# Two slot buffers, re-ordered seam loads and weight splits, and filler matmuls in a gated cross-attention and mixture-of-experts kernel

### Which function is being tuned?

```python
# x: (16,128,256); ctx: (16,128,256); weights of 8 experts: ew1 (8,256,1024), ew2 (8,1024,256)
def xattn(q, k, v, igate_w, igate_b, fgate_w, fgate_b, norm_w):      # k = v = ctx, q = layernorm(x)
    gate_in = concat([q, k, v], -1)
    ig = (gate_in @ igate_w.T + igate_b).transpose(0, 2, 1)
    fg = (gate_in @ fgate_w.T + fgate_b).transpose(0, 2, 1)
    F = cumsum(log_sigmoid(fg), -1)
    log_D = where(ltr, F[:, :, :, None] - F[:, :, None, :] + ig[:, :, None, :], -inf)
    m = max(log_D, -1)
    C = (qh @ kh.T / sqrt(32)) * exp(log_D - m)
    h = C / (maximum(abs(sum(C, -1)), exp(-m)) + 1e-6) @ vh
    return per_head_layernorm(h) * norm_w

def ffn(x, rw1, rb1, rw2, rb2, ew1, eb1, ew2, eb2):                  # x: layernorm of the stream
    logits = relu(x @ rw1 + rb1) @ rw2 + rb2
    vals, ids = top_k(logits, 2)
    probs = softmax(vals)
    pos = running count of each expert over all (token, choice) pairs, in token order
    keep = pos < 1024
    disp[ids, pos] = x * keep
    eo = relu(disp @ ew1 + eb1) @ ew2 + eb2
    return sum over the two choices of eo[ids, pos] * probs * keep

x = x + tanh(g_xattn) * xattn(layernorm(x), ctx, ctx, ...)
x = x + tanh(g_ffn) * ffn(layernorm(x), ...)
```

### What does the change do?

The slot tiles `slot_i` and `meta` exist twice and take turns, each with its own semaphore, so that a pair waits for the DMAs of the pair before the last. The raw loads have a semaphore for each of the two weight matrices. The second matrix of expert 2 is loaded later, behind the issue of tile 1's slot rows; the first keeps its place but waits for one split instead of two. The split of the router's first weight matrix moves from body 1 to the time ahead of pair 0 on ScalarE and VectorE. The copies of centred v of pairs 4 to 7 move from the ends of bodies 0 and 1 to behind the first exponentials of bodies 1 and 2. VectorE's low part of expert 0's first matrix moves ahead of the shares of pair 6; its low part of expert 0's second matrix moves behind the tile schedule, and ScalarE's high part of it one body later. The count of pairs 5 to 7 is issued by TensorE one place earlier. In front of the first tile TensorE gets 40 matmuls of 512 bf16 columns and 16 of 128 or 256 columns on split weights, whose results nothing reads.

```diff
 LAG = 4
 BODIES = PAIRS + LAG
+IDLE_MM = 40
+IDLE_MM_R = 16
...
         over = sb("over", [P, 2, 2])
         slot = sb("slot", [P, 2, 2])
-        slot_i = sb("slot_i", [P, 4], I32)
-        meta = sb("meta", [P, 4, 2], I32)
+        slot_i = sb("slot_i", [P, 2, 4], I32)
+        meta = sb("meta", [P, 2, 4, 2], I32)
...
         norm_in = sem("norm_in")
         tables_init = sem("tables_init")
-        raw_in = sem("raw_in")
+        raw_in = [sem(f"raw_in{part}") for part in range(2)]
         b2_in = sem("b2_in")
...
         pfx_read = sem("pfx_read")
         slots_ready = sem("slots_ready")
-        slots_sent = sem("slots_sent")
+        slots_sent = [sem(f"slots_sent{q}") for q in range(2)]
         cnt_done = sem("cnt_done")
...
             return code % NE % WS
-        def load_weights(eng, e, place):
-            if not (isinstance(e, int) and e == 0):
-                eng.wait_ge(raw_in, 32 * e)
-            for part, src in ((0, ew1), (1, ew2)):
+        def load_weights(eng, e, place, parts=(0, 1)):
+            for part in parts:
+                if not (isinstance(e, int) and e == 0):
+                    eng.wait_ge(raw_in[part], 16 * e)
+                src, n = ((ew1, KC), (ew2, KH))[part]
                 rows = w_raw[:, bass.ds(place, 1), part, :].rearrange("p a n -> p (a n)")
-                n = (KC, KH)[part]
                 eng.dma_start(rows.rearrange("p (k n) -> p k n", k=n),
-                              src[bass.ds(e, 1), :, :].rearrange("a (k p) n -> p (a k) n", p=P)).then_inc(raw_in, 16)
+                              src[bass.ds(e, 1), :, :].rearrange("a (k p) n -> p (a k) n", p=P)).then_inc(raw_in[part], 16)
...
                          eb2.rearrange("e c -> (e c)").partition_broadcast(P)).then_inc(b2_in, 16)
             sp.wait_ge(w1l_ready, 1)
-            sp.wait_ge(w2l_ready, 1)
-            load_weights(sp, 2, 0)
-            sp.wait_ge(slots_sent, 16 * 4 * PAIRS)
+            load_weights(sp, 2, 0, (0,))
+            for q in range(2):
+                sp.wait_ge(slots_sent[q], 16 * 4 * PAIRS // 2)
             sp.dma_start(meta_g[:, 0, :], meta_tab[0:P, :]).then_inc(metag_in[0], 16)
...
             for_gather(1, 1, 0)
+            sp.wait_ge(w2l_ready, 1)
+            load_weights(sp, 2, 0, (1,))
             tile_body(0, False)
...
                     scores(j, 0)
                 hidden(j - 3, 4)
-                if has(j - 4):
+                if has(j - 4) and j <= PAIRS:
                     prefix(j - 4)
...
                     center_v(4 + 2 * j)
                     center_v(5 + 2 * j)
-                hidden(j - 2, 0, 1, 2, 3)
+                hidden(j - 2, 0, 1, 2)
+                if has(j - 3) and j >= PAIRS:
+                    prefix(j - 3)
+                hidden(j - 2, 3)
...
             pe.wait_ge(slots_ready, PAIRS)
             pe.matmul(CNT, tri[:, 1, :], before[:, 0, :], start=True, stop=True).then_inc(cnt_done, 1)
+            for q in range(IDLE_MM):
+                pe.matmul(ps[:, 6, :].rearrange("p (a n) -> p a n", a=2), tri[:, 1, :],
+                          tri[:].rearrange("p a n -> p (a n)").unsqueeze(1).broadcast_to([P, 2, 2 * P]),
+                          start=True, stop=True)
+            pe.wait_ge(w1h_ready, 1)
+            for q in range(IDLE_MM_R):
+                n = P if q % 8 < 4 else 2 * P
+                pe.matmul(ps[:, 6, 0:n], w1h[:, 0, 0, q % 8 * P:q % 8 * P + P], w1h[:, 0, 1, 0:n], start=True, stop=True)
...
                 link(ve.tensor_scalar(over[:], pos[:], float(CAP), float(4 * SLOTS), ALU.is_ge, ALU.mult))
                 link(ve.scalar_tensor_tensor(slot[:], mif[:], float(CAP), pos[:], ALU.mult, ALU.add))
-                reached(ve, slots_sent, 64 * p)
-                link(ve.tensor_tensor(slot_i[:].rearrange("p (b k) -> p b k", b=2), slot[:], over[:], ALU.add))
-                link(ve.tensor_copy(meta[:].rearrange("p (b k) a -> p b k a", b=2)[:, :, :, 0],
+                reached(ve, slots_sent[p % 2], 64 * (p // 2))
+                link(ve.tensor_tensor(slot_i[:, p % 2, :].rearrange("p (b k) -> p b k", b=2), slot[:], over[:], ALU.add))
+                link(ve.tensor_copy(meta[:, p % 2, :, :].rearrange("p (b k) a -> p b k a", b=2)[:, :, :, 0],
                                     tok_sb[:, 2 * p:2 * p + 2].unsqueeze(2).broadcast_to([P, 2, 2])))
-                link(ve.tensor_scalar(meta[:].bitcast(F32)[:, :, 1:2].rearrange("p (b k) a -> p b (k a)", b=2),
+                link(ve.tensor_scalar(meta[:].bitcast(F32)[:, p % 2, :, 1:2].rearrange("p (b k) a -> p b (k a)", b=2),
                                       pr[:], tg[:, 1:2], None, ALU.mult))
...
                 if j == 1:
                     ve.wait_ge(nme_ready, 1)
-                    rest_of_rw1()
                 if has(j - 2):
...
                     residual(j - 1)
                     res_var(j - 1)
+                if j == PAIRS + 1:
+                    rest_of_w1(0, 0)
                 if has(j - 3):
                     shares(j - 3)
-                if j == PAIRS + 1:
-                    rest_of_w1(0, 0)
-                if j == PAIRS + 2:
-                    rest_of_w2(0, 0)
...
             chain.restart(ve)
             gate_curves()
+            rest_of_rw1()
             for j in range(BODIES):
...
                     older_code, before_code = before_code, code
+            rest_of_w2(0, 0)
             ve.wait_ge(b2_in, 16)
...
             def split_off(part, e, place):
-                if part == 0:
-                    act.wait_ge(raw_in, 32 * (e + 1))
+                act.wait_ge(raw_in[part], 16 * (e + 1))
                 w, ready = ((w1h, w1h_ready), (w2h, w2h_ready))[part]
...
                 if j and has(j):
                     decay(j, 0)
-                if j == 1:
-                    split_rw1()
+                if j in (1, 2):
+                    copy_v(2 + 2 * j)
+                    copy_v(3 + 2 * j)
                 relus(j - 3, 4, 5)
...
                     copy_o(j, 0)
                     square_o(j, 0)
-                if j < 2:
-                    copy_v(4 + 2 * j)
-                    copy_v(5 + 2 * j)
                 relus(j - 2, 2, 3)
                 if j == PAIRS:
                     split_off(0, 0, 0)
-                if j == PAIRS + 1:
+                if j == PAIRS + 2:
                     split_off(1, 0, 0)
...
             act.activation(act_warm[:], half[:, 0:1], ACT.Exp)
             copy_v(3)
+            split_rw1()
             decay(0, 0)
...
                 for q in range(4):
                     pool.indirect_dma_start(
-                        meta_tab, bass.IndirectOffsetOnAxis(slot_i[:].bitcast(U32)[:, q:q + 1], 0),
-                        meta[:, q, :], None, bounds_check=SLOTS - 1, oob_is_err=False).then_inc(slots_sent, 16)
+                        meta_tab, bass.IndirectOffsetOnAxis(slot_i[:].bitcast(U32)[:, p % 2, q:q + 1], 0),
+                        meta[:, p % 2, q, :], None, bounds_check=SLOTS - 1, oob_is_err=False).then_inc(slots_sent[p % 2], 16)
...
                 body(j)
-            pool.wait_ge(slots_sent, 16 * 4 * (NB // 2))
+            for q in range(2):
+                pool.wait_ge(slots_sent[q], 16 * 4 * PAIRS // 2)
             pool.wait_ge(rows_out, 32 * PAIRS)
             def gather(i, u, j):
```

### What does the profiler show before the change?

How to read it: one execution, slowest core, us unless ns; L and a number is a source line. 1 busy time by engine, 2 the same in 40 slices (tenths; PEclk the granted TensorE clock), 3 DMA queues, 4 the chain that set the end, 5 groups by cost and what they waited for, 6 DMA issues and landing times.

```text
span 503.4 us, 12091 instructions
## 1 busy us (share of the span) xinstructions
PE 428.7 (85%) x3150; PEld 381.5 (76%) x3151; DVE 291.6 (58%) x672; ACT 251.3 (50%) x501; POOL 212.5 (42%) x257
## 2 busy tenths in 40 slices
PE   3988889996998840499997899989889999999970
PEld 2768888996887630388986799878779999999970
DVE  2922585886788667276478455665855555445540
ACT  2454757684775560173582444637634444444430
POOL 1201354377576533513542454345244444444321
PEclk9997668897999985599999999999999999999996
DMA  8702232853224605337326632254122222222210
GB/s 278 211 7 85 85 123 87 285 91 88 88 84 151 184 2 168 87 125 210 44 31 198 195 45 34 40 171 72 28 37 44 33 33 42 42 42 42 31 24 10
DMA packets 44367, 46.29 MB, mean 92 GB/s; under 512 B 16705, under 2 KB 38849, under 8 KB 44209
## 3 DMA queue, kind: packets, MB, share of 16 engines
q1 hardware_dynamic: 30576, 27.27, 18.7%
q0 software_dynamic: 8512, 10.26, 12.3%
q10 hardware_dynamic: 5248, 8.39, 4.9%
HBM read 36.24 MB, written 9.73 MB: 91 GB/s over the span
## 4 chain that ended last, share of the span: by engine, by line
PE 68%; DVE 8%; DMA 7%; issue 6%; ACT 5%; POOL 2%; ACTq 2%; DVEq 1%; POOLq 0%; SPq 0%
PE ps L792 20%; PE ps L772 18%; PE ps L636 9%; PE ps L781 6%; PE ps L612 4%; DMA meta_tab<-meta,slot_i 4%; PE ps L587 2%; ACT d_sb L1199 2%; DMA pairs<-in_L_ffn_ew_dram 2%; POOL meta_tab L1407 1%; DVE w2l L924 1%; PE ps L761 1%; PE ps L562 1%; PE ps L597 1%; DMA pairs<-in_x_dram 1%
## 5 line engine op out<-in xcount | busy, mean ns | idle before, releaser
L435 POOL TENSOR_TENSOR spare<-half 128x1 f32<-128x1 f32 x100 | 40.0, 400 | 175.3 <-ACT pairs L1339 124.7
L792 PE MATMUL ps<-w2h,hTh 128*128 x312 | 91.0, 292 | 13.5 <-DVE hTl L1135 13.5
L792 PE MATMUL ps<-w2h,hTl 128*128 x312 | 88.1, 283 | 0.0
L792 PE MATMUL ps<-w2l,hTh 128*128 x312 | 88.1, 282 | 0.0
L1449 POOL DMA_INDIRECT out_dram<-pairs,meta_s x39 | 63.7, 1633 | 26.7 <-POOL spare L435 21.2
L792 PEld LDWEIGHTS ps<-w2h,hTh 128*128 128x128 f32 x312 | 59.1, 189 | 16.2 <-issue 16.0
L1339 ACT ACTIVATE pairs<-pairs,meta_s 128x256 f32<-128x256 f32 x39 | 19.9, 510 | 93.1 <-DVE pairs L1141 72.7
L792 PEld LDWEIGHTS ps<-w2l,hTh 128*128 128x128 f32 x312 | 58.7, 188 | 0.0
L792 PEld LDWEIGHTS ps<-w2h,hTl 128*128 128x128 f32 x312 | 58.6, 188 | 0.0
L1326 ACT ACTIVATE pairs<-ps 128x1024 f32<-128x1024 f32 x39 | 40.0, 1025 | 37.1 <-PE ps L772 20.1
L1126 DVE TENSOR_TENSOR pairs<-ps,b 128x512 f32<-128x512 f32 x78 | 50.2, 685 | 13.4 <-PE ps L781 13.4
(11 more groups left out here) (168 smaller groups left out, 858.7 us busy)
## 6 DMA issues: line engine op xcount, KB each, us to landing
pairs<-in_L_ffn_ew_dram SPq DMA_DIRECT2D x8, 1024.0 KB
pairs<-in_L_ffn_ew_dram ACTq DMA_DIRECT2D x8, 1024.0 KB
m_bc<-m_dram SPq DMA_DIRECT2D x14, 512.0 KB, 3.8
pairs<-in_ctx_dram SPq DMA_DIRECT2D x8, 256.0 KB, 5.5
pairs<-in_x_dram SPq DMA_DIRECT2D x8, 256.0 KB, 5.8
out_dram<-xr SPq DMA_DIRECT2D x8, 256.0 KB, 2.5
xf_tab<-xf SPq DMA_DIRECT2D x8, 256.0 KB, 3.4
hbuf<-in_L_ffn_rw_dram SPq DMA_DIRECT2D x1, 1024.0 KB
```

Source lines behind the costliest of these rows:

```text
L435: step.inc(pool.tensor_tensor(spare[:], half[:, 0:1], half[:, 0:1], ALU.add))
L792: ins = pe.matmul(YP, t[:, m, :], w[:, bass.ds(place_of(code), 1), m, :].rearrange("p a n -> p (a n)"), start=first, stop=last)
```

### How fast was the old version?

| | |
|---|---|
| time, median of 3 runs | 503.6 us (503.5 to 506.06) |
| the profiled execution's own time | 505.24 us |
| its span in the trace | 503.4 us |
| granted TensorE clock, mean of the span | 0.927 of full speed |
| TensorE matmul busy | 428.7 us (85%) |
| VectorE, ScalarE, GpSimd busy | 291.6, 251.3, 212.5 us |
| TensorE busy from 190 to 208 us, at the seam | 0.87 us, granted clock 0.50 |
| TensorE busy from 113 to 121 us | 3.81 us, granted clock 0.89 |
| TensorE busy from 40 to 113 us | 68.38 us, granted clock 0.81 |
| share of the chain that ended last | TensorE 68%, VectorE 8%, DMA 7% |

### What was expected?

Two stages meet in one serial seam, so time saved ahead of the first tile counts fully; the 39 tiles, TensorE nearly full, stay. Head 3.5, buffer 2.3, seam 5.5: 11.3 us off 503.6 gives 492.3 us, range 487.5 to 497.5.

### Faster or slower?

The edit saved 2.2% of the run time.

The changed kernel takes 492.27 us (median of 10 runs, 489.71 to 496.9), the kernel before 503.55 us beside it (median of 10, 499.72 to 511.43). The ratio is 0.9783, 95% interval 0.9738 to 0.9828: 10.9 us, between 8.7 and 13.2. Some executions of a kernel fall into a slower state; every ratio here is taken over the others alone and is therefore not exactly the quotient of the two medians.

What follows compares the result with a forecast made beforehand.

Steps and rivals of the forecast that it cites:

- the seam: Between tile stage and first attention tile: earlier slots, clock-holding fillers, less a late-load loss; 5.5 us saved in sum.
- The head: Bodies 0 and 1: copies behind the exponentials bring weighting about 2 us earlier, router split fills a gap; 3.5 us saved.
- The second buffer: At 113 to 118 us: removes VectorE's 4.27 us wait for the earlier pair's slot DMAs; taken as 2.3 us.
- the mid-stage wait: VectorE 4.27 us behind the earlier pair's slot DMAs at 113 to 118 us; removal counted as 2.3 us, ScalarE copies being late.
- the 1.84 us wait at the seam: Wait for the slot tiles after the two 2.3 us splits ahead of the last slot work; named under the seam's gain.
- slots that come earlier: At the seam: last slots about 5 us earlier, with the DMAs, the read-back and the gather behind them.
- the fillers: Ahead of tile 0: hold the clock, layer 1 about 3.05 instead of 4.48 us; with the transpose, 1.5 us saved.
- the late load: At the seam: the late 1 MB load runs beside the first gather; minus 1 us, an estimate.

### Why was the prediction right, and which of its terms were not?

The total was forecast at 492.3 us and measured at 492.27. The main cause of the gain is the second slot buffer: the kernel before with the two buffers alone ran at 0.9822 of its time (0.9766 to 0.9879), which is 9.0 us, and the changed kernel with the wait for the previous pair's DMAs put back ran at 0.9921 where it has 0.9783, a loss of 6.9 us of its 10.9. The next largest part, the re-ordered head, brought 3.8 us alone and 1.3 us when taken back; run side by side, the kernel with the two buffers alone took 497.77 us and the one with the new head alone 503.45 us. That the total came out to the tenth is luck: the forecast sum held a term for the buffers that was too small, one for the seam that was too large, and the two cancel. The measured parts don't add up to 10.9 us so closely: the two tested alone give 12.8 us, the four taken back one by one 8 us.

1. **The head, forecast at 3.5 us: right.** Moving the copies of centred v behind the next exponentials, and the router split ahead of pair 0, in the kernel before alone gave a ratio of 0.9925 (0.9879 to 0.9971), 3.8 us; taken back from the changed kernel it gave 1.3 us, with an interval of about 3.6 us to either side. In the traces the stretch from the gates to the first router logits is 45.5 to 49.0 us in three executions with the old head (mean 47.1) and 41.6 to 43.0 us in five with the new (mean 42.4), so 4.8 us, but part of this is clock. In the executions in which the granted clock of this stretch was 0.80 to 0.81 it took 45.53 us with the old head and 42.72, 42.72 and 43.01 us with the new, so 2.5 to 2.8 us. The mechanism is the one forecast: VectorE's wait for body 1's exponentials fell from 6.76 to 3.70 us.

2. **The second buffer, forecast at 2.3 us for the mid-stage wait and the 1.84 us wait at the seam: too small.** It measured 9.0 us alone and 6.9 us when the old wait was put back. The step that was mis-sized was to read its worth from those two waits. For the 2.3 us themselves there is no proof. The stretch between the router logits on both sides of the mid-stage wait took 19.95 us in the kernel before and 20.07 us in that kernel with the new head, and 17.7 to 18.1 us in four kernels with free buffers, which is the 2 us forecast. But the changed kernel with the wait put back took 18.11 us there too, in spite of a wait of 4.15 us, and the changed kernel itself took 14.84 us in its one profile, 2.8 us less than the same code without the fillers that come later. So single profiles don't settle this term. One reason that a wait of over 4 us is worth so little is that ScalarE is late at the same place: with the buffers alone its copy of the logits still came 2.85 us late, and TensorE stood 1.64 us for it. What held ScalarE there no record shows; the profile names only a remote releaser.

3. **The seam, forecast at 5.5 us: the step that failed.** It was reckoned as 5 us for slots that come earlier, 1.5 us for the fillers and minus 1 us for the late load.
   - The slots do come 4.0 us earlier (last router logits to last slots: 10.11 us before, 6.09 in the changed kernel). Of this, 1.8 us is the buffers (8.31 us with them alone), which is the 1.84 us wait that the forecast named, and 2.2 us the new order.
   - From the last slots to the first gathered tile it now takes 17.45 us instead of 14.81, so 2.6 us are given back. The load of expert 2's weights used to run from about 191 to 197 us, done when the last slot DMA was issued at 197.35 us. With both matrices loaded together but the slots earlier, it meets the last slot DMA, which lands after 5.40 us instead of 3.63 (the DMA engines were busy for 0.89 of the 6 us up to its start); with the second matrix behind the schedule it meets the first gather, 4.84 us instead of 2.97. The forecast had a loss of 1 us here and knew only the second collision.
   - The fillers are worth nothing (ratio 0.9780 without them, 0.9783 with them). They end 5.1 us before the gathered tile is there, and layer 1 of tile 0 takes 5.16 us at a clock of 0.54, as against 5.22 us without them.
   - Together the seam is 24.92 us before and 23.54 after in the two profiles, a gain of 1.4 us, and most of that is the buffers' wait. With the old order back in the changed kernel the time ratio was 0.9787, 0.2 us from the changed kernel, with about 3.7 us to either side.

4. **Whether the buffers are worth more with the new order is not shown.** In the trace with the new order and the old wait, the last three pairs waited 3.57, 5.64 and 5.71 us for the DMAs of the pair before, and the last logits to the last slots took 14.08 us, more than the 10.11 of the kernel before. From the last logits to the first gathered tile that is 31.6 us against 23.5 with free buffers. With the old order and the new head the same two figures are 26.6 and 24.9 us. By these traces the order without the buffers would be a loss of 5 us. By the times it is none: the kernel with new head, new order and the old wait ran at 0.9921, the one with the new head alone at 0.9925. And the buffers were worth 6.9 us with either order (0.9925 to 0.9787 with the old, 0.9921 to 0.9783 with the new).

5. **What stays open** is where the 7 to 9 us of the buffers arise. The traces hold 2 us in mid-stage at most, and with the buffers alone the seam gained nothing (25.17 us against 24.92, since the last slot DMA met the weight load and took 5.65 us). Part may be clock. The granted clock was 0.923 in the kernel before and 0.932 with the buffers alone beside it, 0.943 with the old wait put back and 0.949 in the changed kernel (means of the runs that the ratios use). As an estimate, that is 10 us and 7 us less at the lower of the two clocks; had TensorE been busy throughout, this would be worth about 5 and 3 us, so up to half of the gain. Whether the waits bring the clock down, or the clock only follows a shorter idle time, no run separates: the mid-stage wait stands in three traces, and the stretch at the lower clock close by lasted 6.8 us in two of them and 10.3 us in the third, against 6.8 or 6.9 us in four of the five traces without it and 3.4 us in the fifth. That the buffers are the largest part is shown from both sides; how their gain divides over the stretches is not.

### What carries over to other kernels?

A tile from which small DMAs are stored wants a second buffer as much as one that is loaded into. Time that buffer alone: here the waits it removed were 7.7 us in sum in one order and 19.1 us in another, and it was worth the same 6.9 us in both, so the waits don't tell its worth. Where single profiles of the same code differ by 3 us in a stretch, a term of 2 us needs timed runs. Count what a moved bulk load will meet at its new place, and at the old one once everything else has moved. Matmuls meant to hold the clock have to reach up to the work they serve; if they end microseconds before it, their number doesn't matter.

### What did the runs show of the hardware?

- The last indirect DMA of slots took 3.5 to 3.6 us to land by itself, 5.40 and 5.65 us beside a 2 MB weight load, and 4.66 us where that load ended about 1 us after its issue. In mid-stage, in the kernel before, one issued at 108.40 us took 9.54 us, which made the wait of 4.27 us; why it took so long was not found. A gather of 128 rows took 2.87 to 2.97 us alone and 4.84 to 4.97 us beside a load of 1 MB. GpSimd's own record of the slot DMA in the changed kernel is only 1.17 us long where its landing took 3.52. The Trainium skill ("Perfetto Trace Analysis", DMA Instruction — SWDGE (GPSIMD)) says that the profiler ends such an instruction when its descriptors are generated, not when the data has moved; these numbers agree.
- After the fillers the granted clock was still 0.95 on average over 5.1 us without work, and 0.54 over the 6.8 us of work behind them. The drop came just in time to hit the work. Over the span the fillers raised the mean granted clock from 0.935 to 0.949 and left the time as it was, so a higher mean clock is not by itself a gain.
- The same instructions ran at a different clock from one execution to the next: the 32 matmuls that spread the first maxima, ahead of pair 0, took 5.36 us at a granted clock of 0.68 in the profile before, and 3.73 us at 1.00 in the changed kernel's and in that of the two buffers alone, whose code is the same up to there.
